# Dense stage of a four-layer post-norm stack: another order of the second chunk's rows and of the last tile of a chunk

### Which function is being tuned?

```python
x = _layernorm(x + attn_out @ Wo.T + bo)            # 4096 rows of 256
def fp4_quant_dequant(x):                           # blocks of 16
    scale = max(max(abs(xb)) / 6, 1e-12)
    return grid[searchsorted(mid, abs(xb / scale))] * sign(xb) * scale
def fp4_linear(x, w):
    return einsum('bsk,nk->bsn', fp4_quant_dequant(x), fp4_quant_dequant(w))
h = silu(fp4_linear(x, w_gate)) * fp4_linear(x, w_up)    # 704 wide
x = _layernorm(x + fp4_linear(h, w_down))
```

### Which lines change?

In the list of TensorE the first tile of the second chunk (`out_rows(TPC)`) stays ahead of the first `up`, and its other three tiles go behind that product; the turning of the down weights follows at once on the first tile. ScalarE copies the heads of tile 4 ahead of the first norm and those of tile 5 behind it, and the others after the first chunk's turned rows; the absolute values of the first chunk's quantization move into the middle of the copies of the down weights. VectorE's `stats_z` is split into the sum (`add_rows`) and the statistics: at the start those of tile 4 go into the middle of the first quantization, and in a chunk's last tile the sum goes ahead of the quantization of `h`. In that tile ScalarE takes the absolute values after it has copied the turned rows of the next chunk.

```diff
@@ -1412,17 +1412,13 @@
                 pe.wait_ge(s["w"], up_to(32))
                 turn_heads(0, 0)
                 for k in range(TPC):
-                    if k + 1 < TPC:
-                        turn_heads(k + 1, 0)
+                    turn_heads(k + 1, 0)
                     out_rows(k)
                     turn_up(k)
                 for n in range(TPC, len(gu)):
                     turn_up(n)
-                turn_heads(TPC, 0)
-                for k in range(TPC, 2 * TPC):
-                    if k + 1 < 2 * TPC:
-                        turn_heads(k + 1, 0)
-                    out_rows(k)
+                turn_heads(TPC + 1, 0)
+                out_rows(TPC)
                 for f in range(FT):
                     pe.wait_ge(sw["q"], up_to(3 * WQ))
                     pe.wait_ge(sw["ev"], up_to(len(gu) + max(0, f - 1)))
@@ -1430,8 +1426,12 @@
                         mm = pe.transpose(ps_t[0:rows_of(f), f % 2, n * P:(n + 1) * P], wd[:, n * F + f * P:n * F + f * P + rows_of(f)],
                                           ident[:])
                     mm.then_inc(sw["tr"], 1)
-                turn_rows(0, 2 * TPC, 0)
+                turn_rows(0, TPC + 2, 0)
                 up(0)
+                for k in range(TPC + 1, 2 * TPC):
+                    if k > TPC + 1:
+                        turn_heads(k, 1)
+                    out_rows(k)
                 pe.wait_ge(sw["ev"], up_to(len(gu) + FT))
                 for i in range(NT):
                     c, t = divmod(i, TPC)
@@ -1522,24 +1522,28 @@
                     act.activation(zd[:, c % 2, t, :], ps_d[:, 0:D], ACT.Copy).then_inc(s["zd"], 1)
 
                 act.wait_ge(s["eps"], up_to(1))
-                for k in range(TPC):
+                for k in range(TPC + 1):
                     heads(k)
                 root_z(0)
                 norm_z(0)
-                size_rows(0)
-                for k in range(TPC, 2 * TPC):
-                    heads(k)
+                heads(TPC + 1)
                 act.wait_ge(sw["ev"], up_to(len(gu)))
                 for f in range(FT):
                     act.wait_ge(sw["tr"], up_to(len(gu) + f + 1))
+                    if f == FT // 2:
+                        size_rows(0)
                     act.activation(wdn[0:rows_of(f), f, :], ps_t[0:rows_of(f), f % 2, 0:D], ACT.Copy).then_inc(sw["ev"], 1)
                 rows(0)
-                silu(0)
+                for k in range(TPC + 2, 2 * TPC):
+                    if k == TPC + 3:
+                        silu(0)
+                    heads(k)
                 for i in range(NT):
                     c, t = divmod(i, TPC)
                     if i + FAR < NT:
                         heads(i + FAR)
-                    size_hidden(i)
+                    if t < TPC - 1:
+                        size_hidden(i)
                     if t == 2 and c + 1 < CHUNKS:
                         size_rows(c + 1)
                     if t == 0 and c + 1 < CHUNKS:
@@ -1548,6 +1552,8 @@
                         root_d(c - 2)
                     if t == TPC - 1 and c + 1 < CHUNKS:
                         rows(c + 1)
+                    if t == TPC - 1:
+                        size_hidden(i)
                     if t < TPC - 1 and i + 1 < NT:
                         silu(i + 1)
                     if i:
@@ -1577,7 +1583,7 @@
                     dst = wgu[:, kc, :].rearrange("k (n j) -> k j n", j=WROWS)[:, r0:r0 + many, :]
                     dve.tensor_copy(dst, up_bank(n % 5)[:, 0:many * P].rearrange("p (j n) -> p j n", n=P)).then_inc(sw["ev"], 1)
 
-                def stats_z(k):
+                def add_rows(k):
                     c, t = divmod(k, TPC)
                     dve.wait_ge(s["y"], up_to(k + 1))
                     if t == 0:
@@ -1585,6 +1591,9 @@
                         if c >= 2:
                             dve.wait_ge(s["znorm"], up_to((c - 1) * TPC))
                     dve.tensor_tensor(z[:, c % 2, t, :], ps_y[:, 0:D], x[:, c % 2, t, :], ALU.add).then_inc(s["zc"], 1)
+
+                def stats_z(k):
+                    c, t = divmod(k, TPC)
                     dve.wait_ge(s["zc"], up_to(2 * k + 1))
                     dve.bn_stats(stz[:, t, :], z[:, c % 2, t, :]).then_inc(s["zc"], 1)
 
@@ -1634,6 +1643,7 @@
                     quantize_short(dve, s["q"], s["size"], QS * i, sizes_to_hidden(i), k, h[:], hq[:, i % 2], fsc[:, 0], fsc[:, 1], vf[:], mf[:])
 
                 for k in range(TPC):
+                    add_rows(k)
                     stats_z(k)
                     if k + 1 < TPC:
                         keep_up(k)
@@ -1644,13 +1654,19 @@
                     keep_up(n)
                 for k in range(QS):
                     quantize_rows(0, k)
-                for k in range(TPC, 2 * TPC):
+                    if k == 3:
+                        add_rows(TPC)
+                        stats_z(TPC)
+                for k in range(TPC + 1, 2 * TPC):
+                    add_rows(k)
                     stats_z(k)
                 for i in range(NT):
                     c, t = divmod(i, TPC)
                     dve.wait_ge(s["silu"], up_to(i + 1))
                     dve.wait_ge(s["q"], up_to(QS * i))
                     dve.tensor_tensor(h[:], sg[:, i % 2], ps_u[:, F:2 * F], ALU.mult).then_inc(s["h"], 1)
+                    if t == TPC - 1 and i - 1 + FAR < NT:
+                        add_rows(i - 1 + FAR)
                     dve.wait_ge(s["h"], up_to(i + 1))
                     for k in range(QS):
                         quantize_hidden(i, k)
```

### Where does the old version spend its time?

The page is one execution under the profiler, slowest core; times in us unless marked ns, Lnnn a source line. Parts: engine busy times, 40 slices in busy tenths (PEclk is TensorE's granted clock), DMA queues, the critical chain, the costliest instruction groups (busy, mean ns, idle before and its releaser), DMA issues. The chain is left out here.

```text
span 3283.6 us, 66435 instructions
## 1 busy us (share of the span) xinstructions
PE 3015.9 (92%) x23140; PEld 1703.8 (52%) x23141; DVE 2384.8 (73%) x6464; ACT 1824.1 (56%) x2273; POOL 1437.5 (44%) x737
## 2 busy tenths in 40 slices
PE   4679999999999999999987899989999958999997
PEld 2233333333333333333333566556666748999996
DVE  5689999999999899999975788845665553333334
ACT  5236888888888888888886444432332223111112
POOL 3347787787778778787874001000011131111110
PEclk8788999999999999999999899989999979999999
DMA  5874443223444432344420111030000016555555
GB/s 139 197 203 115 94 83 85 74 67 79 96 96 86 84 72 74 71 96 96 99 67 9 34 26 31 1 103 1 15 17 21 20 55 199 181 179 185 181 178 203
DMA packets 201716, 304.68 MB, mean 93 GB/s; under 512 B 86208, under 2 KB 150560, under 8 KB 199264
## 3 DMA queue, kind: packets, MB, share of 16 engines
q1 hardware_dynamic: 192224, 277.73, 32.8%
q0 software_dynamic: 7632, 22.16, 1.9%
q10 hardware_dynamic: 1584, 1.21, 0.1%
HBM read 238.91 MB, written 62.13 MB: 92 GB/s over the span
## 5 line engine op out<-in xcount | busy, mean ns | idle before, releaser
L904 DVE CUSTOM_DVE_ANT_0 ps_r<-ps_r,toep 128x512 f32<-128x512 f32 x1894 | 1252.5, 715 | 74.6 <-PE ps_r L833 34.9
L1009 ACT ACTIVATE prob<-ps_s,csc 128x1024 f32<-128x1024 f32 x768 | 831.5, 1118 | 164.7 <-PE ps_s L857 142.6
L963 POOL TENSOR_TENSOR tb<-tb,toep 128x1024 f32<-128x1024 f32 x240 | 568.6, 2369 | 268.9 <-ACT tb L999 234.1
L833 PE MATMUL ps_r<-w 96*128 96x512 bf16 x1894 | 647.5, 383 | 8.1 <-DVE mp L904 4.1
L966 POOL TENSOR_TENSOR tb<-tb,mb 128x1024 f32<-128x1024 f32 x256 | 613.4, 2396 | 61.3 <-DVE tb L917 42.5
L873 PE MATMUL ps_o<-prob,vp 128*32 128x256 f32 x8192 | 549.9, 386 | 1.2 <-ACT prob L1006 0.9
L833 PEld LDWEIGHTS ps_r<-w 96*128 96x128 bf16 x1894 | 181.8, 97 | 403.7 <-DVE mp L904 256.2
L873 PEld LDWEIGHTS ps_o<-prob,vp 128*32 128x32 f32 x8192 | 214.1, 109 | 271.3 <-issue 178.1
L1807 POOL DMA_INDIRECT slots_scratch<-l_xh,l_place x64 | 63.2, 987 | 620.3 <-PE ps_lr L1833 389.1
L857 PE MATMUL ps_s<-p 120*128 120x512 bf16 (+1 forms) x1024 | 305.4, 382 | 30.7 <-DVE tb L917 15.1
L857 PE MATMUL ps_s<-w 120*128 120x512 bf16 (+1 forms) x1024 | 306.5, 381 | 10.7 <-ACT tb L999 9.2
(11 more groups left out here) (327 smaller groups left out, 3685.6 us busy)
## 6 DMA issues: line engine op xcount, KB each, us to landing
moe_w<-in_W_dram SPq DMA_DIRECT2D x71, 1024.0 KB, 5.3
w<-scr_scratch SPq DMA_DIRECT2D x176, 192.0 KB
mb<-mrow_scratch SPq DMA_DIRECT2D x16, 2048.0 KB, 8.0
scr_scratch<-part SPq DMA_DIRECT2D x64, 384.0 KB, 7.3
p<-scr_scratch SPq DMA_DIRECT2D x112, 192.0 KB
w<-scr_scratch SPq DMA_DIRECT2D x80, 128.0 KB
moe_pt<-slots_scratch SPq DMA_DIRECT2D x72, 132.0 KB, 2.1
vscr_scratch<-vsb SPq DMA_DIRECT2D x8, 1024.0 KB, 8.9
```

Source lines behind the costliest of these rows:

```text
L833: pe.matmul(ps_r[:, bank, :], buf[:, hh, 0, qt * P:(qt + 1) * P], buf[:, hh, 1, kc * CH:(kc + 1) * CH], start=True, stop=True)\
L904: dve.tensor_tensor_reduce(ps_r[:, bank, :], ps_r[:, bank, :], toep[:, col:col + CH], 1.0, -3.0e38, ALU.mult, ALU.max, mp[:, whose.par, hh ...
L963: pool.tensor_tensor(tb[:, k % DIAGS], tb[:, k % DIAGS], toep[:, col:col + CH].unsqueeze(1) .broadcast_to([P, 2, CH]), ALU.mult).then_inc( ...
L1009: act.activation(prob[:, n % RING], ps_s[:, mine % 2], ACT.Exp, scale=csc[:, qb * TB + kb:qb * TB + kb + 1]).then_inc(s["exp"], 1)
```

### What were the times without the change?

| | |
|---|---|
| median of three runs | 3286.98 us (3280.61 to 3294.07) |
| profiled execution, its own time | 3285.37 us |
| its span | 3283.6 us |
| mean granted TensorE clock | 0.956 |
| TensorE busy | 3015.9 us, 92% |
| VectorE busy | 2384.8 us, 73% |
| ScalarE busy | 1824.1 us, 56% |
| dense stage: first and last `up` matmul start | 1828.3 and 2153.8 us |
| TensorE busy from 1880 to 2120 us | 229.58 of 240 us |

### What happened to the run time?

The kernel now needs 0.61% less time.

The median after the change is 3264.15 us (3262.18 to 3271.78, five runs), against 3283.02 us before in the runs beside it: the ratio is 0.9939, with a 95% interval from 0.9925 to 0.9953. The medians are 18.9 us apart; the interval of the ratio is 15 to 25 us, its middle about 20. (The 3283.02 us are the median of five runs; the first three of them are the 3286.98 us that the prediction starts from.) The profiled execution after it took 3271.78 us, with a span of 3270.0 us and a mean granted clock of 0.954.

What follows compares the result with a forecast made beforehand. The prediction took TensorE as the limit of the dense feed-forward stage. Chunk ends 9, waits for copies 1 and start 1 summed to 11 us, so about 3276 us, range 3266 to 3286.

Steps and rivals of the forecast that it cites:

- TensorE bounds the stage, and only its gaps are to be had: Dense feed-forward stage, some 375 us: TensorE is nearly always busy between 1880 and 2120 us, so only idle gaps count.
- The six chunk ends give nearly all of the 8.9 us: Ends of six chunks: output rows no longer wait for VectorE's sum, gaining nearly all of 8.9 us.
- I count 1 us: Up product's waits for ScalarE's copies of turned rows, 4.0 us in two places, should shrink; 1 us counted.
- Almost nothing at the start, counted as 1 us: First up product could start near 1818 us, not 1828.28; three rows before h and half clock limit gain to 1 us.
- The way to a slower time: the sum ahead delays the quantization: Start loses about 5 us, delayed quantization returns the 9 us: about 3293 us; chance of over 0.5% slower 0.03.

### Why was the prediction too small?

The main cause of the gain is at the chunk ends, where TensorE passes from the last gate-and-up product of four tiles to the first of the next four. There both lists which TensorE waits for now run ahead: VectorE's sum, which frees the accumulator of the output rows, and ScalarE's copies, which feed the next product; at the last end, which has no output rows, the copies alone count. With the chunk ends alone changed the kernel took 3266.84 us against 3284.12 us, ratio 0.9933, and its dense stage was 16.36 us shorter; with the start alone changed the ratio was 0.9989, and the part that the start sets was 1.0 us shorter. The whole change made the stage 17.52 us shorter: 11.3 us at the six chunk ends that have output rows, 5.2 us at the last one, 1.0 us at the start.

- **TensorE bounds the stage, and only its gaps are to be had.** Right. From 1880 to 2120 us its idle time went from 10.4 to 1.4 us, and every full chunk now takes 40.50 us.
- **The six chunk ends give nearly all of the 8.9 us that TensorE is shown to wait for VectorE's sum.** Right in mechanism, too small: they gave 11.3 us. The step that failed is reading a pipelined engine's recorded idle as the whole loss. At the end of the fourth chunk TensorE lost 1.43 us from the turned rows to the product and showed 1.04 us of idle. Of the other 0.39 us, 0.17 lies ahead of the rows: without a wait their matmuls start 0.43 us after those that turn the rows, which are shown as 0.60 us long. The other 0.22 lies between rows and product, where no idle was recorded; with ScalarE's copies alone put ahead, this step took 0.97 us instead of 1.22, so it was the copies that held the product there. The Trainium skill ("Perfetto Trace Analysis", the section on identifying the most-contended engine) says that matmul busy time is not a good measure of how close a kernel is to roofline, because matmuls are pipelined. No run here measures that; for idle time this trace shows the like, with 1.04 us shown of 1.43.
- **"I count 1 us" for the product's waits for the copies, 4.0 us in two places.** This is the other mis-sized term, and the larger miss; the prediction gave no working for the 1 us. The last chunk end gave 5.2 us. The 3.20 us wait there became 0.83 us, which is 2.4 us; the other 2.8 us are the clock. By the end of the wait it had fallen to half, and the product behind took 7.77 us instead of 4.96. The prediction spoke of the clock at the start alone and didn't look for it behind the other waits. With ScalarE's old order put back at this end alone, the wait was 3.19 us, the product 7.77 us, and 5.16 us came back.
- **Almost nothing at the start, counted as 1 us.** Right in the compared traces, and in part by luck. The first product starts 9.5 us sooner, but runs partly at half clock (6.73 us) with three rows behind it, as the prediction feared, so that the first tile's `h` comes only 2.6 us sooner. What took most of that back was not in the prediction: the second product ran partly at half clock as well (6.69 us), and the fourth starts 1.0 us sooner. In two other executions with the old start the clock fell at the third product, and against those the new start is worth up to 3.9 us.
- **The way to a slower time: the sum ahead delays the quantization.** It does by 0.4 us, and by itself the sum ahead is no gain: with only the sum put ahead the kernel took 3288.6 us, ratio 1.0009 (0.9994 to 1.0025). The waits for VectorE's sum were gone, and in their place the product waited 10.7 us at the six ends for ScalarE's copies, which stand behind the delayed quantization's absolute values. With ScalarE's order changed too, TensorE no longer waits at these ends.

So the terms came to 9 + 1 + 1 = 11 us where the trace shows 11.3 + 5.2 + 1.0 = 17.5. That alone does not carry the time out of the stated range: from the 3286.98 us that the sum was taken off, 17.5 us lead to 3269.5 us, and the range began at 3266. The starting time was the third error. It was the median of three runs that lay 13 us apart; with two more it was 3283.02 us, 4.0 us less. Of the 11.9 us between the forecast 3276 us and the measured 3264.15 us, 6.5 are the two terms and 4.0 the starting time; 1.4 us are left.

What stays open is this rest, between 17.5 us in the traces and 18.9 us between the medians; the interval of 15 to 25 us holds both. Chunk ends that wait can also bring the half clock: with the start alone changed, products behind waits of 2.35 and 2.14 us lost 1.2 and 1.7 us. The profiled execution before lost nothing in that way at its six ends; whether others did was not seen. How much the start gives in the typical run is as open: 1.0 to 3.9 us in the traces, 0.3 to 6.9 us by the interval of the runs with the start alone changed.

### What carries over to other kernels?

Where an engine waits at a hand-over, follow both of its inputs to the end before pricing one: here each of the two new orders alone was worth at most 3.3 us at the six ends, and together 11.3 us. The profile's list of waits names what came last, and what stands right behind it shows only when that is gone. On a pipelined TensorE, measure the gap from start to start against an undisturbed sequence, and look at the granted clock in the microseconds behind each wait. And where a forecast is a few microseconds, look at how far the runs behind the starting time lie apart: here that time was 4 us off, a third of the 11 us forecast.

### What did the runs show of the hardware?

TensorE's granted clock fell to half (1.2 GHz) after short waits in a stage that was otherwise busy, but not after every one. At the last chunk end the wait was 3.19 to 3.20 us in four kernels: the step behind it, from the product's start to the next one's, took 10.92 us before, 10.91 us with that end put back, 9.75 us with the start alone changed, and 8.11 us, at full clock all through, with only VectorE's sum put ahead. At the first chunk end the wait was 2.35 us both before and with the start alone changed; the step behind took 8.38 us and 9.56 us. At the start a wait of 1.88 us stood ahead of the third product in four kernels, which took 4.99 us in two of them and 6.69 us in two. So the length of a wait alone doesn't decide it here; what else does was not settled. The Trainium skill ("TensorE: Matmul & The Clock Gate", Part 1) says that the gate passes half or all of the pulses by how busy the engine has been lately; the windows agree on the two levels, 0.50 and 1.00, with means between them in a window in which the level changed.
